# Mixture-of-experts routing by pairs of batches into fixed regions per expert

## The diff under test

Each expert gets a fixed region of the DRAM array, as long as its group's row tiles plus one, for each of two groups (batches 0 to 11 and 12 to 15). Every pair of batches is searched, ranked and placed in one even step, with running row numbers per expert (`base`) carried on; its eight indirect stores go out one by one in the slots of the next step and a half. Behind a group, eight indirect stores of blank rows pad the experts' last tiles, and a list is worked out of the expert and the address of every tile; SyncE reads the address from it. The blank fill is of seven tiles, in step 13. The up and down weights come by expert in steps 4 to 11. The steps are all written out, where steps 4 to 11 were a loop. The first tile begins at slot 8 of step 16. The number of tiles stays 78.

```diff
-GROUP_B = (LAST - 2, B - (LAST - 2))
+GROUP_B = (12, B - 12)
...
+CAP = [n + 1 for n in GROUP_TILES]
+REGION = [0, EXPERTS * CAP[0]]
+BLANK_AT = REGION[1] + EXPERTS * CAP[1]
+BLANKS = EXPERTS - 1
+SORTED_TILES = BLANK_AT + BLANKS
...
+TILES_AT = 8
+TILES_IN = 2 * UNITS - TILES_AT
+def tile_of_slot(t, n):
+    return (t - B) * UNITS + n - TILES_AT
+LONE = 6
+TOP_AT, CHOOSE_AT, RANK_AT, PLACE_AT, LIST_AT = TILES_IN + 1, TILES_IN + 3, TILES_IN + 6, TILES_IN + 8, TILES_IN + 10
+LIST_STEPS = 12
+assert LIST_AT + LIST_STEPS // 2 <= LONE * RING
+SORT_AT = {2: (0, 0), 4: (0, 1), 6: (0, 2), 8: (0, 3), 10: (1, 0), 11: (1, 1)}
+SORT_LATER_AT = {0: (1, 2), 2: (1, 3)}
+PAD_AT = {1: 0, 3: 1, 5: 2, 7: 3, 9: 4}
+PAD_LATER_AT = {1: 5, 3: 6, 4: 7}
...
+SORT_BY_TILE = {6: (6, 0, 0), 7: (6, 0, 1), 9: (6, 0, 2), 10: (6, 0, 3), 12: (6, 1, 0), 13: (6, 1, 1), 15: (6, 1, 2), 16: (6, 1, 3),
+                29: (7, 0, 0), 30: (7, 0, 1), 32: (7, 0, 2), 33: (7, 0, 3), 35: (7, 1, 0), 36: (7, 1, 1), 38: (7, 1, 2), 39: (7, 1, 3)}
+PAD_BY_TILE = {27: 0, 28: 1, 40: 2, 41: 3, 43: 4, 44: 5, 46: 6, 47: 7}
+POOL_ALONE = 8 * RING
...
-                    for dst, src in ((wfc_s[:, :, 0:HID], w_fc), (wfc_s[:, :, HID:HID + HC], b_fc)):
-                        sp.dma_start(dst, src).then_inc(S["loaded_c"], 16)
-                if s.t == 2:
-                    for dst, src in ((wproj_s[:], w_proj), (wfc_s[:, :, HID + HC:], b_proj.broadcast_to([P, EXPERTS, D]))):
-                        sp.dma_start(dst, src).then_inc(S["loaded_c"], 16)
                 if s.t == 3:
                     sp.dma_start(gates[:], gate_dram[:, D:2 * D].rearrange("(o b) d -> o b d", o=1).broadcast_to([P, B, D])
                                  ).then_inc(S["gate_in"], 16)
+                if 0 <= s.t - 4 < EXPERTS:
+                    e = s.t - 4
+                    sp.dma_start(wfc_s[:, e, 0:HID], w_fc[:, e]).then_inc(S["loaded_c"], 16)
+                    sp.dma_start(wproj_s[:, e], w_proj[:, e]).then_inc(S["loaded_c"], 16)
+                if s.t == 4 + EXPERTS:
+                    for dst, src in ((wfc_s[:, :, HID:HID + HC], b_fc),
+                                     (wfc_s[:, :, HID + HC:], b_proj.broadcast_to([P, EXPERTS, D]))):
+                        sp.dma_start(dst, src).then_inc(S["loaded_c"], 16)
+                if s.t == 5 + EXPERTS:
                     sp.wait_ge(S["loaded_w"], 48)
-                    sp.dma_start(sorted_dram.rearrange("(p t) r -> p t r", p=P),
-                                 blank_s[:].bitcast(F32).rearrange("p (o r) -> p o r", o=1).broadcast_to([P, ALL_ROW_TILES, ROW])
+                    sp.dma_start(sorted_dram[BLANK_AT * P:].rearrange("(p t) r -> p t r", p=P),
+                                 blank_s[:].bitcast(F32).rearrange("p (o r) -> p o r", o=1).broadcast_to([P, BLANKS, ROW])
                                  ).then_inc(S["blank_out"], 16)
...
-            sorted_v = sorted_dram.rearrange("(i u p) r -> p i u r", u=RING, p=P)
+            steps(emit)
+            tiles_v = sorted_dram.rearrange("(n p) r -> p n r", p=P)
             def load_row(i, u):
+                at = sp.value_load(entry(tile_at, i, u), min_val=0, max_val=SORTED_TILES - 1)
                 if not isinstance(i, int):
                     sp.wait_ge(y_sent[u], i * 16)
                     sp.sem_inc(S["sp_passed"], 1)
                 elif i > 0:
                     sp.wait_ge(y_sent[u], 16 * i)
-                sp.dma_start(row_in[u], sorted_v[:, bass.ds(i, 1), u, :].rearrange("p i r -> p (i r)")
+                sp.dma_start(row_in[u], tiles_v[:, bass.ds(at, 1), :].rearrange("p i r -> p (i r)")
                              ).then_inc(row_loaded[u], 16)
...
+            sp.wait_ge(S["listed"], 1)
+            sp.wait_ge(S["blank_out"], 16)
+            sp.wait_ge(S["padded_a"], 16 * EXPERTS)
             sp.wait_ge(S["sorted_a"], 16 * 2 * GROUP_TILES[0])
...
+            def sort_rows(p, k, n, signal):
+                nc.gpsimd.indirect_dma_start(
+                    sorted_dram, bass.IndirectOffsetOnAxis(ap=slots[:, n, k:k + 1], axis=0),
+                    rows[:, FOUR * (p % 2) + n, :], None).then_inc(signal, 16)
+            def pad(group, e):
+                if e == 0:
+                    pool.wait_ge(S["pads_ready"], group + 1)
+                nc.gpsimd.indirect_dma_start(
+                    sorted_dram, bass.IndirectOffsetOnAxis(ap=pad_slots[:, group, e:e + 1], axis=0),
+                    blank_s[:].bitcast(F32), None).then_inc(padded_sem[group], 16)
+            def sort_by_tile(m):
+                if m in SORT_BY_TILE:
+                    p, k, n = SORT_BY_TILE[m]
+                    before_p = (p - GROUP_PAIRS[0]) * 2 * FOUR
+                    if n == 0 and k == 0:
+                        pool.wait_ge(S["slots_done"], p + 1)
+                        pool.wait_ge(S["shared"], 2 * p + 2)
+                        pool.wait_ge(S["rows_done"], PAIR * (p + 1))
+                    elif n == 0:
+                        pool.wait_ge(S["sorted_b"], 16 * (before_p + FOUR))
+                    if n == 0:
+                        tails(k, p, places_s[:, k, FOUR * p:FOUR * p + FOUR])
+                        pool.wait_ge(S["tails_done"], 4 * p + 2 * k + 2)
+                    sort_rows(p, k, n, S["sorted_b"])
+                if m in PAD_BY_TILE:
+                    pad(1, PAD_BY_TILE[m])
+            def sort_last(s, k, n):
...
+                    if s.sorts() and s.t < B and n in SORT_AT:
+                        sort_some(s, *SORT_AT[n])
+                    if s.routes() and s.t <= B and n in SORT_LATER_AT and s.pair >= 1:
+                        sort_last(s, *SORT_LATER_AT[n])
+                    if s.t == B - 1 and n in PAD_AT:
+                        pad(0, PAD_AT[n])
+                    if s.t == B and n in PAD_LATER_AT:
+                        pad(0, PAD_LATER_AT[n])
+                    m = tile_of_slot(s.t, n)
+                    if m >= 1:
+                        send(*round_of(m - 1))
+                        sort_by_tile(m - 1)
+            steps(emit)
+            for m in range(TILES_IN - 1, POOL_ALONE):
+                send(*round_of(m))
+                sort_by_tile(m)
...
                 for n in range(UNITS):
-                    if s.t == B + 1 and n >= TILES_AT:
-                        if n == TILES_AT:
-                            act_e.wait_ge(S["z_done"], 2 * B)
-                            for u in range(2):
-                                turned_out(0, u)
-                        gelu_and_turned(*round_of(n - TILES_AT))
                     u, d = exp_unit(n)
                     if s.has(d):
                         exp(u, d)
                     if n in HEADS_OUT_AT and s.has(HEADS_OUT_AT[n][1]):
                         heads_out(*HEADS_OUT_AT[n])
+                    m = tile_of_slot(s.t, n)
+                    if m == -1:
+                        act_e.wait_ge(S["z_done"], 2 * B)
+                        act_e.wait_ge(S["x1_done"], B - 1)
+                        for u in range(2):
+                            turned_out(0, u)
+                    elif m >= 0:
+                        gelu_and_turned(*round_of(m))
...
+            def find_top(s):
+                s.pair_wait(dve, S["logits_done"], 0, 2, 2)
+                for n in range(FOUR):
                     nc.vector.max(top[:, n, :], lg[:, n, :]).then_inc(S["top_done"], 1)
-                dve.wait_ge(S["top_done"], tiles[-1] + 1)
-                for n in tiles:
+            def find_at(s):
+                s.pair_wait(dve, S["top_done"], 0, FOUR, FOUR)
+                for n in range(FOUR):
                     nc.vector.max_index(top_at[:, n, :], top[:, n, :], lg[:, n, :]).then_inc(S["at_done"], 1)
...
+            def find_gap(s):
+                nc.vector.tensor_tensor(gap[:], top[:, :, 1], top[:, :, 0], ALU.subtract).then_inc(S["gap_done"], 1)
+                s.pair_wait(dve, S["at_done"], 0, FOUR, FOUR)
+                nc.vector.tensor_copy(top_f[:], top_at[:, :, 0:2]).then_inc(S["top_f_done"], 1)
+            def find_hot(s):
+                s.pair_wait(dve, S["top_f_done"], 0, 1, 1)
+                nc.vector.tensor_tensor(hot[:], iota_r.rearrange("p (o k e) -> p o k e", o=1, k=1).broadcast_to(chances),
+                                        top_f[:].rearrange("p n (k o) -> p n k o", o=1).broadcast_to(chances),
+                                        ALU.is_equal).then_inc(S["hot_done"], 1)
+            def choose(s):
+                s.pair_wait(dve, S["hot_done"], 0, 1, 1)
+                nc.vector.tensor_tensor(chosen[:, 0:FOUR], hot[:, :, 0], hot[:, :, 1], ALU.add).then_inc(S["chosen_done"], 1)
...
+            def place(s):
+                s.pair_wait(dve, S["rank_mm"], 0, 1, 1)
+                if s.pair > 0:
+                    s.pair_wait(dve, S["based"], 1, 1, 1)
+                wide = [P, FOUR + 1, EXPERTS]
+                bank = misc[BANK["router"]]
```

(152 more changed lines are left out.)

486 lines of the change are left out of this document (202 added, 284 removed).

## What the kernel has to compute

```python
# B=16, T=256, D=128, 16 heads of 8, 8 experts of hidden size 512, top 2, f32
sa, ca, ga, sb, cb, gb = split((silu(c) @ wmod), 6)    # ga, gb clamped to |g| >= 0.25
h = layernorm(x) * (1 + ca) + sa
x = x + ga * causal_attention_with_rope(h)
h = layernorm(x) * (1 + cb) + sb
p, e = top2(softmax(h @ router.T)); p = p / p.sum()
y = sum_k p[k] * (gelu(h @ w_fc[e[k]] + b_fc[e[k]]) @ w_proj[e[k]] + b_proj[e[k]])
out = x + gb * y
```

## Baseline

| | us |
|---|---|
| median of 3 runs | 740.84 |
| the profiled execution, its own time | 746.82 |
| its span | 745.1 |
| PE busy | 531.1 (71%) |
| DVE busy | 425.8 (57%) |
| ACT busy | 307.8 (41%) |
| POOL busy | 336.4 (45%) |
| mean granted TensorE clock | 0.863 |

### Its profile

How to read it: one execution, slowest core, us unless ns; L and a number is a source line. 1 busy time by engine, 2 the same in 40 slices (tenths; PEclk the granted TensorE clock), 3 DMA queues, 4 the chain that set the end, 5 groups by cost and what they waited for, 6 DMA issues and landing times.

```text
span 745.1 us, 13855 instructions
## 1 busy us (share of the span) xinstructions
PE 531.1 (71%) x3976; PEld 413.6 (56%) x3976; DVE 425.8 (57%) x1180; ACT 307.8 (41%) x859; POOL 336.4 (45%) x438
## 2 busy tenths in 40 slices
PE   0547777743787787788767775868776666899960
PEld 0325555532555565566545543547776666899950
DVE  3545677451567766776696754624573333467753
ACT  0003444221344443444442522535673444677740
POOL 7112244130234334424434767761646556456552
PEclk9768999776898998999898987967998889999985
DMA  3023556899331133123303314101112222133433
GB/s 97 25 71 103 117 174 204 164 130 133 95 102 57 46 102 101 37 66 102 95 16 100 90 58 125 49 29 29 48 43 65 52 57 57 51 83 111 128 98 115
DMA packets 77498, 63.77 MB, mean 86 GB/s; under 512 B 9810, under 2 KB 71771, under 8 KB 77328
## 3 DMA queue, kind: packets, MB, share of 16 engines
q1 hardware_dynamic: 71888, 54.27, 31.2%
q0 software_dynamic: 4544, 8.47, 3.4%
q10 hardware_dynamic: 1024, 0.53, 0.3%
HBM read 25.40 MB, written 16.69 MB: 56 GB/s over the span
## 4 chain that ended last, share of the span: by engine, by line
PE 35%; DVE 22%; issue 15%; SPq 11%; DMA 7%; ACT 4%; another core or an unknown queue 2%; POOL 2%; DVEq 1%; POOLq 0%; ACTq 0%
PE ps_sc L1288 7%; DVE maxima L1146 5%; SPq L454 5%; PE ps_pv L1417 4%; PE ps_pv L1295 3%; PE ps_max L1295 3%; DVE z L929 3%; PE ps_sc L1386 2%; PE ps_sc L1390 2%; PE misc L1432 2%; PE misc L1462 2%; ACT after_k L747 2%; PE ps_max L1365 2%; DMA k_diags<-k_stack 2%
## 5 line engine op out<-in xcount | busy, mean ns | idle before, releaser
L782 ACT ACTIVATE probs<-ps_sc 128x512 f32<-128x512 f32 x192 | 114.2, 597 | 265.0 <-PE ps_sc L1386 161.9
L1146 DVE TENSOR_REDUCE maxima<-ps_max 128x2 f32<-128x512 f32 (+1 forms) x192 | 131.5, 686 | 138.0 <-PE ps_max L1367 90.0
L650 POOL TENSOR_SCALAR_AFFINE_SELECT probs<-probs 128x512 f32<-128x512 f32 x128 | 83.6, 660 | 116.9 <-ACT probs L782 115.9
L618 POOL DMA_INDIRECT results<-after_k x78 | 79.4, 1018 | 87.0 <-DVE after_k L945 66.8
L1288 PE MATMUL ps_sc<-x_in,after_k 128*128 128x128 f32 x624 | 92.4, 295 | 27.3 <-ACT x_in L753 14.0
L1288 PEld LDWEIGHTS ps_sc<-x_in,after_k 128*128 128x128 f32 x624 | 82.2, 205 | 32.4 <-issue 16.4
L747 ACT ACTIVATE after_k<-ps_sc,after_k 128x128 f32<-128x128 f32 x312 | 98.6, 374 | 1.2 <-PE ps_sc L1288 0.9
L1386 PE MATMUL ps_sc<-q_stacks,k_diags 128*128 128x256 f32 x256 | 71.7, 367 | 27.7 <-DMA q_stacks<-shift_t 27.7
L1417 PE MATMUL ps_pv<-probs,v_wides 128*32 128x256 f32 (+1 forms) x1024 | 66.5, 386 | 21.3 <-POOL probs L650 17.3
L609 POOL DMA_INDIRECT sorted_rows<-rows,slots x64 | 64.1, 1001 | 18.1 <-issue 16.6
L1386 PEld LDWEIGHTS ps_sc<-q_stacks,k_diags 128*128 128x128 f32 x256 | 46.8, 223 | 30.0 <-DMA q_stacks<-shift_t 19.6
(11 more groups left out here) (149 smaller groups left out, 970.9 us busy)
## 6 DMA issues: line engine op xcount, KB each, us to landing
k_diags<-k_stack SPq DMA_DIRECT2D x64, 128.0 KB
sorted_rows<-blank_s SPq DMA_DIRECT2D x1, 5070.0 KB, 51.2
after_k<-sorted_rows SPq DMA_DIRECT2D x78, 65.0 KB
k_stack<-high SPq DMA_DIRECT2D x32, 128.0 KB, 2.1
q_stacks<-high SPq DMA_DIRECT2D x32, 128.0 KB
gate_now<-gate_rows SPq DMA_DIRECT2D x16, 256.0 KB
x_in<-in_x SPq DMA_DIRECT2D x16, 128.0 KB, 2.3
k_stack<-low SPq DMA_DIRECT2D x16, 128.0 KB, 2.1
```

Of the source, the lines that this page charges most:

```text
L618: nc.gpsimd.indirect_dma_start(result_dram, bass.IndirectOffsetOnAxis(ap=row_in[u][:, D + 1:D + 2].bitcast(U32), axis=0), y_out[u], None, ...
L650: nc.gpsimd.affine_select(four, four, [[0, 4], [1, P]], ALU.is_ge, 0.0, base=0, channel_multiplier=-1).then_inc(S["causal_done"], 1)
L782: nc.scalar.activation(probs[:, g % 2, c], ps_sc[u % 2][:], ACT.Exp, scale=SCALE).then_inc(S["exp_done"], 1)
L1146: nc.vector.tensor_reduce(to, of, AX, ALU.max).then_inc(S["max_done"], 1)
```

## On the chip

The edit saved 7.1% of the run time.

The changed kernel takes 685.73 us, the median of 4 runs (683.01 to 689.58), against 741.44 us (733.06 to 745.77, 4 runs) for the kernel before. The ratio is 0.9287, with a 95% interval of 0.9192 to 0.9383. Ratios leave out slow runs, executions over 1.5% above the fastest of the same kernel. The profiled execution took 686.46 us, with a span of 683.9 us and a mean granted clock of 0.924.

What follows compares the result with a forecast made beforehand. Engines hand work on inside each attention step, so whatever holds a step's transfers was taken to show in step time. Gains of 30 + 4 + 12 - 8 + 6 + 6 = 50 us gave 691 us, between 670 and 712.

Steps and rivals of the forecast that it cites:

- main mechanism: Attention steps 3 to 5: the 5,070 KB blank store holds the sync queue; taking it out returns 30 us.
- the term for the weights: Attention steps 1 to 3: loading weights in pieces frees them of some waits, 4 us, an estimate.
- the cost of routing by pairs: Attention steps: pairwise routing costs 0.7 us in each of twelve steps, an estimate, 8 us in the sum.
- the term for the second group's stores: Tile phase: 24 second-group stores share GpSimd with the sends; made two in three tiles, perhaps 6 us back.
- The late steps: Steps 11 to 14 and 15: pairwise routing with single stores between causal masks saves about 12 of 15 us.
- The start of the tiles: End of the attention steps: first tile moves to slot 8 of the step before, rows already loaded, 6 us.
- The final pass: End of the kernel: twelve final batches in three rounds press VectorE, two fewer stand behind the end: even.

## Afterwards

### Why the prediction held, and which of its terms did not

The forecast was 691 us, and the kernel takes 685.73 us. Its main mechanism was right: a long store in the sync queue held the attention steps, and taking it out is the largest part of the gain. Around it, the term for the weights shows no gain, the cost of routing by pairs was put at half its size, the term for the second group's stores has no support, and the gain of writing out the loop was missing.

Stretches are measured between fixed instructions of the profiles: a ScalarE copy (`high<-roped`) that comes once in each attention step, and VectorE's first and last weighted sum of the tiles. A kernel has one profile each, and profiles of variants that leave a stretch untouched differ by 2 to 3 us in the steps and by more behind them.

**The main cause.** The largest part of the gain is one transfer taken out of the sync queue: the 5,070 KB store of blank rows, ahead of step 4's loads. In the kernel before, the issue of the next 128 KB load took 38.82 us behind it, and steps 3 to 5 took 80.1 us; now that issue takes 2.62 us and the two steps 54.8 us. With the store put back alone, to an array that nothing reads, the two steps took 76.7 us again and the kernel 714.67 us. The forecast said 30 us; the stretch gave 25.3 us and the store alone 21.9 us. It was too large because it held the stretch against two steps of 25.5 us, while the changed kernel's own steps there take 54.8 us, as their first weight pieces pass through the same queue: with the weights loaded whole earlier on, they took 49.2 us. The kernel before with only its loop written out has the store and whole weights, and took 77.1 us there. So without weight pieces in the way the store is worth up to 27.9 us, near the forecast, the loop cost 3.0 us in these steps, and the pieces took 5.6 us back: 25.3 us. In six pieces over six steps the same bytes cost 10.4 us in place of 21.9 us; whether the half that stays comes of the bytes or of each piece's own turn in the queue is open. The Trainium skill (DMA: Bandwidth & Descriptors, Queues, rings and completion order) says that on each DMA engine descriptors are consumed in ring order. The trace agrees: the fill was issued at 135.16 us and landed 51.2 us later, so at 186 us or a little after, and a `k_stack` transfer that the chain follows from 181.53 us was not done before 188.9 us, 7.4 us where the median one landed in 2.1 us. DMA engines that were merely full would give the same picture.

**The weights by expert.** The forecast gave this 4 us. The first steps did win 4.4 us, but the step as argued stopped there, and the pieces cost it again behind step 3. With the weights loaded whole the kernel took 682.00 us against 685.73 us; it reached step 3 5.9 us later, won 5.6 us back by step 5, and was 3.4 us ahead at step 14, which is little more than the spread. The term is zero within the spread, or slightly negative, not plus 4.

**The missing term.** The change also writes out the loop of steps 4 to 11, and the forecast counted nothing for it. With only that done to the kernel before, steps 5 to 11 took 141.0 us in place of 152.3 us, 1.9 us a step, and the kernel 729.94 us; steps 3 to 5 took another 3.0 us less. The chain's "issue" share over those steps fell from 25.4 to 14.0 us, as much as the whole difference. The Trainium skill (Runtime: NRT & Kernel Launch, Instruction fetch mechanics) holds that a taken branch to a page outside the fetch window forces a fetch before execution goes on. No run here parts that from the loop's register and semaphore instructions, which went away with it.

**The cost of routing by pairs.** The forecast said 0.7 us a step. Steps 5 to 11 took 151.5 us in the changed kernel and 141.0 us in the written-out kernel before. With the weights loaded whole, the changed kernel took 149.4 us there. The 8.4 us that are left, 1.4 us a step, go to the pairwise search, placing and stores: about twice the forecast, with a spread of 2 to 3 us over the six steps. It was hidden in the result, as the loop's end paid for it: those steps gained 0.7 us net, which is nothing within the spread.

**The late steps.** About 12 us were forecast and 11.3 us came, from 88.7 to 77.4 us over three steps. The 11.3 us are net of what the pairs cost in these steps. With the loop written out alone they still took 90.1 us, and with the weights whole or the first tile late they stayed at 75.8 and 78.8 us, so by elimination the routing is what changed them. That stores placed singly between masks matter was shown the other way round: in the changed kernel with a pair's stores put out in two clumps of four, nine steps took 9 to 12 us more, and the kernel 703.40 us. In the kernel before, six stores stand back to back ahead of the mask at 431.19 us, and PE, idle for 3.95 us, starts to weigh at 431.90 us. How much the block of placing and listing on VectorE in step 12 (399.23 to about 404.6 us in the old profile) had in the old cost was not tried alone: it holds VectorE for 5.4 us, and the next maxima wait behind it.

**The start of the tiles.** 6 us were forecast, and the stretch gave 11.9 us. The stretch is the one from step 14 to the first weighted sum, 70.8 us before and 58.9 us after. With the first tile back in its old slot it took 65.3 us and the kernel 691.35 us. But three other variants that start the tiles early and touch nothing in this stretch took 59.8 to 63.8 us there, and by its ratio to the kernel before in its own job (0.9281 against 0.9287) the late start cost nothing. So the early start gave between 1.5 and 6.4 us, and the forecast's 6 us are its upper end. The other 5.5 us came without it. Their source, read from the traces and not tried alone, is the stores again. In the kernel before, PE waits in this stretch for two causal masks that stand behind four and six row stores on GpSimd, 4.99 and 4.41 us; with the stores single and the tiles late it waits 3.3 us in all. What is left to gain there is in the changed kernel's chain from 403 to 462 us: 13.6% of it stands on row stores and 12.1% on the new pad stores, 15.2 us together.

**The second group's stores between the tiles.** 6 us were forecast for their wider spacing. The stretch from first to last weighted sum shrank from 204.3 to 199.5 us, but it also took 199.3 us in the kernel before with its steps written out, where no store had moved. The variants of the changed kernel that leave the tiles alone took 202.2 to 206.5 us. That step of the forecast has no support. The 24 stores still share GpSimd with the sends; the first 30 intervals between weighted sums took 82.7 us in place of 95.8, and the other 47 took 116.8 in place of 108.5.

**The final pass.** It was called even: the last 17 intervals between weighted sums grew from 34.9 to 38.1 us, as four batches instead of two share six tiles, and the stretch behind the end shrank from 24.9 to 22.0 us. Those cancel, as forecast.

By the profiles the sum is 4.4 + 25.3 + 0.7 + 11.3 + 11.9 + 4.7 + 2.9 = 61.2 us, and 55.7 us between the medians. The forecast's 50 us came close partly by luck: the gain of 14 us from writing out the loop (11.3 and 3.0), which it did not count, met a routing cost twice as large as thought and two terms, of 4 and 6 us, that do not show.

### What to carry to other kernels

A long issue in the sync queue is charged to the transfer that waits, not to the one that stands ahead of it: look one row up, and move or shrink that transfer, since here one store of 5 MB cost twice what its bytes cost in pieces. When a change also turns a loop into straight code, give that a term of its own, and measure it in the old kernel alone; it can hide what the rest of the change costs. A gain of a few microseconds in one stretch of one profile needs a second profile in which that stretch is untouched. Indirect stores that share an engine with small steps of the critical path go one at a time between them, not in clumps.

### What was not expected of the hardware

A hardware loop of two long steps cost 1.9 us a step over the same steps written out, all of it under "issue" in the chain. The 5,070 KB store of 520-byte rows moved at 101 GB/s (5,191,680 bytes in 51.2 us). The DMA engines were 88% busy over the 80 us around it, against 38% in the changed kernel. PE was busy for 48.78 us of that window against 63.28 us, and its granted clock was 0.77 of the full 2.4 GHz against 0.89, a mean over both of its levels.
